# Attention layers: transposes placed beside the value products, a 32-bit causal mask, and the second layer's v computed as rows of the k projection

### Which function is being tuned?

```python
# layer 0: 16 heads of 16, rope on q and k, causal
scores = einsum('bhqd,bhkd->bhqk', q, k) * scale
scores = where(causal, scores, finfo(float32).min)
ex = exp(scores - max(scores, -1)); attn = ex / (sum(ex, -1) + 1e-08)
o = einsum('bhqk,bhkd->bhqd', attn, v);  out = o @ w_out.T + b_out

# layer 1: 16 query heads, one k and one v of width 16, no mask
q = x @ Wq + bq;  k = x @ Wk + bk;  v = x @ Wv + bv
scores = einsum('bhqd,bkd->bhqk', q, k) * scale
out = einsum('bhqk,bkd->bhqd', softmax(scores), v) @ Wo + bo
```

### What was edited?

Three things change. First, the transposes of x, of the row maxima and of the raw outputs move from the end of the step to the place right behind the value products ("sums"); in the first layer one exponent score followed there, in the second two maxima and one exponent score. Second, the mask and the unit matrix that adds it are F32R instead of BF16. Third, in the second layer the weights of v are put beside those of k with 16 empty columns between them, so that the k projection gives 48 rows, of which 32 to 47 are v with its bias; in step 4 of the next batch four transposes bring these rows to the tokens' partitions, and VectorE copies them without adding a bias. The separate weights and biases of v of the second layer are gone.

```diff
+    VROW = 2 * HD
+    KV = VROW + HD
...
-        kf = sb("k_projected", [P, 2, S]) if causal else sb("k_projected", [HD, S])
+        kf = sb("k_projected", [P, 2, S]) if causal else sb("k_projected", [KV, S])
...
-        QKC = 2 * D if causal else D + HD
+        QKC = 2 * D if causal else D + KV
...
-            mask = sb("causal_mask", [P, P], BF16)
-            ident16 = sb("identity_16", [P, P], BF16)
+            mask = sb("causal_mask", [P, P], F32R)
+            unit = sb("unit", [P, P], F32R)
...
-                                    mm = pe.matmul(m_ps[:, m_bank(part), col + qb * P:col + w], ident16[:], mask[:],
+                                    mm = pe.matmul(m_ps[:, m_bank(part), col + qb * P:col + w], unit[:], mask[:],
                                                    start=False, stop=True)
...
+                        def turns():
+
+                            if not causal and s == V_AT[0] and exists(b + 1):
+                                pe.wait_ge(qk_evac, (b + 2) * NQ)
+                                ps = bank("x0", (v_evac, b + 2))
+                                for t in range(TB):
+                                    mm = pe.transpose(ps[:, t * HD:(t + 1) * HD], kf[VROW:VROW + HD, t * P:(t + 1) * P],
+                                                      ident[VROW:VROW + HD, VROW:VROW + HD])
+                                mm.then_inc(v_made, 1)
+
+                            if s in XT_AT and exists(b + 2):
+                                c = XT_AT.index(s)
+                                pe.wait_ge(xn_landed, (b + 3) * DMA)
+                                ps = bank("x0", (xt_split, (b + 2) * KC + c + 1))
+                                for t in range(TB):
+                                    mm = pe.transpose(ps[:, t * P:(t + 1) * P], xn[:, t, c * P:(c + 1) * P], ident[:])
+                                mm.then_inc(xt_turned, 1)
+
+                            if s % GH == MAX_AT:
+                                bt, gt = (b, g + 1) if g + 1 < GROUPS else (b + 1, 0)
+                                if exists(bt):
+                                    pe.wait_ge(m_reduced, (bt * H + gt * GH + GH) * NM)
+                                    ps = bank("x1", (mx_split, bt * GROUPS + gt + 1))
+                                    pe.transpose(ps[0:GH * TB, 0:P], mx[:, gt * GH * TB:(gt + 1) * GH * TB],
+                                                 ident[:]).then_inc(mx_turned, 1)
+
+                            if s % GH == 2:
+                                bt, gt = (b, g - 2) if g >= 2 else (b - 1, g + 2)
+                                if exists(bt):
+                                    G = bt * GROUPS + gt
+                                    pe.wait_ge(o_evac, G + 1)
+                                    ps = bank("x1", (o_normed, G + 1))
+                                    for t in range(TB):
+                                        mm = pe.transpose(ps[:, t * P:(t + 1) * P], osb[:, t * P:(t + 1) * P], ident[:])
+                                    mm.then_inc(o_turned, 1)
...
                         for step in TURNS:
                             if step == "sums":
                                 sums()
+                                turns()
                             elif step[0] == "max":
                                 row_scores(step[1])
                             else:
                                 exp_scores(step[1])
 
-                        if s in V_AT[:NV] and exists(b + 1):
+                        if causal and s in V_AT[:NV] and exists(b + 1):
...
-                        if s in XT_AT and exists(b + 2):
-                            c = XT_AT.index(s)
-                            pe.wait_ge(xn_landed, (b + 3) * DMA)
-                            ps = bank("x0", (xt_split, (b + 2) * KC + c + 1))
-                            for t in range(TB):
-                                mm = pe.transpose(ps[:, t * P:(t + 1) * P], xn[:, t, c * P:(c + 1) * P], ident[:])
-                            mm.then_inc(xt_turned, 1)
...
-                            n = P if causal or i < 2 else HD
+                            n = P if causal or i < 2 else KV
...
-                        if s % GH == MAX_AT:
-                            bt, gt = (b, g + 1) if g + 1 < GROUPS else (b + 1, 0)
-                            if exists(bt):
-                                pe.wait_ge(m_reduced, (bt * H + gt * GH + GH) * NM)
-                                ps = bank("x1", (mx_split, bt * GROUPS + gt + 1))
-                                pe.transpose(ps[0:GH * TB, 0:P], mx[:, gt * GH * TB:(gt + 1) * GH * TB],
-                                             ident[:]).then_inc(mx_turned, 1)
-
-                        if s % GH == 2:
-                            bt, gt = (b, g - 2) if g >= 2 else (b - 1, g + 2)
-                            if exists(bt):
-                                G = bt * GROUPS + gt
-                                pe.wait_ge(o_evac, G + 1)
-                                ps = bank("x1", (o_normed, G + 1))
-                                for t in range(TB):
-                                    mm = pe.transpose(ps[:, t * P:(t + 1) * P], osb[:, t * P:(t + 1) * P], ident[:])
-                                mm.then_inc(o_turned, 1)
...
-                            at(act, v_made, (b + 2) * NV)
+                            at(act, *((v_made, (b + 2) * NV) if causal else (qk_made, (b + 2) * NQ)))
...
+                                at(act, v_made, b + 2)
+                                dst, n = kf[:], KV
...
-                            bias = spread(bv[:], [[0, n], [HD, KVH], [1, HD]])
-                            dve.tensor_tensor(dst, src, bias, ALU.add).then_inc(v_evac, 1)
+                            if causal:
+                                bias = spread(bv[:], [[0, n], [HD, KVH], [1, HD]])
+                                dve.tensor_tensor(dst, src, bias, ALU.add).then_inc(v_evac, 1)
+                            else:
+                                dve.tensor_copy(dst, src).then_inc(v_evac, 1)
...
+    gap = np.zeros((D, HD), np.float32)
+    a["l1_wqk"] = chunks(np.concatenate([f["L1_attn_Wq"][:, order], f["L1_attn_Wk"][:, one_head], gap, f["L1_attn_Wv"]], 1))
...
```

More of the change, by code:

```diff
@@ L218, in attention_layer @@
         ident = sb("identity", [P, P])
-        QKC = 2 * D if causal else D + HD
+        QKC = 2 * D if causal else D + KV
         wqk = [sb(f"w_qk_{p}", [P, KC, QKC], F32R) for p in ("hi", "lo")]
-        wv = [sb(f"w_v_{p}", [P, KC, VC], F32R) for p in ("hi", "lo")]
         wo = [sb(f"w_o_{p}", [P, KC, D], F32R) for p in ("hi", "lo")]
         bqk = sb("b_qk", [P, NQ])
-        bv = sb("b_v", [P, VC])
         if causal:
+            wv = [sb(f"w_v_{p}", [P, KC, VC], F32R) for p in ("hi", "lo")]
+            bv = sb("b_v", [P, VC])
             prods = sb("rope_products", [P, 4, S])
@@ L269, in attention_layer @@
             (w_qkv[0], *[w.rearrange("p c n -> p (c n)") for w in wqk]),
-            (w_qkv[1], *[w.rearrange("p c n -> p (c n)") for w in wv]),
+            *([(w_qkv[1], *[w.rearrange("p c n -> p (c n)") for w in wv])] if causal else []),
             (w_out, *[w.rearrange("p c n -> p (c n)") for w in wo]),
-        ], stage, [(ident[:], ident_in), (bqk[:], b_qkv[0]), (bv[:], b_qkv[1]), (bo[:], b_out),
-                   *([(cs[:], tables[0])] if causal else [])], const_landed)
+        ], stage, [(ident[:], ident_in), (bqk[:], b_qkv[0]), (bo[:], b_out),
+                   *([(cs[:], tables[0]), (bv[:], b_qkv[1])] if causal else [])], const_landed)
         def x_start(b):
@@ L486, in body @@
                                 at(act, ks_landed, (b + 1) * 3 * DMA)
-                                act.activation(k_parts[:, 0], kf[:], ACT.Copy).then_inc(k_hi, 1)
+                                act.activation(k_parts[:, 0], kf[0:HD], ACT.Copy).then_inc(k_hi, 1)
                         if s in XT_AT and exists(b + 2):
@@ L522, in body @@
                                 at(act, k_split, b + 2)
-                                dst, n = kf[:], HD
+                                at(act, v_made, b + 2)
+                                dst, n = kf[:], KV
                             act.activation(dst, x0_ps[0:n, 0, :], ACT.Identity, bias=bqk[0:n, i:i + 1]).then_inc(qk_evac, 1)
@@ L591, in other_work @@
                         if qb >= (2 if causal else 3) and s == 3 and exists(b + 1):
-                            lo_part(k_parts, rot if causal else kf, k_hi, k_split)
+                            lo_part(k_parts, rot if causal else kf[0:HD], k_hi, k_split)
                         if qb == 1 and s in OT_AT and exists(b - 1):
@@ L666, in _ @@
                 if causal:
-                    pool.memset(ident16[:], 1.0)
-                    pool.memset(mask[:], 0.0).then_inc(const_made, 1)
+                    pool.memset(unit[:].bitcast(F32), 1.0)
+                    pool.memset(mask[:].bitcast(F32), 0.0).then_inc(const_made, 1)
```

(10 more changed lines are left out.)

### Where does the old version spend its time?

How to read it: one execution, slowest core, us unless ns; L and a number is a source line. 1 busy time by engine, 2 the same in 40 slices (tenths; PEclk the granted TensorE clock), 3 DMA queues, 4 the chain that set the end, 5 groups by cost and what they waited for, 6 DMA issues and landing times. The chain is left out here.

```text
span 3669.4 us, 60922 instructions
## 1 busy us (share of the span) xinstructions
PE 3002.7 (82%) x19480; PEld 2149.4 (59%) x19480; DVE 2216.7 (60%) x5286; ACT 1842.6 (50%) x3454; POOL 1552.5 (42%) x1721
## 2 busy tenths in 40 slices
PE   5999999999966564399999319999999999996575
PEld 3666666666655454399999314555555555555464
DVE  4676766676744343444444547777777777774465
ACT  2555555555632231266666325666565565662144
POOL 5364545454436666388888520011011011013456
PEclk8999999999977777699999658999999999995588
DMA  4556565655425554488888972222222222213432
GB/s 108 108 120 108 120 108 119 108 120 108 91 92 173 170 174 163 125 143 144 142 145 145 234 218 46 67 66 60 68 63 58 72 63 56 68 42 132 142 98 87
DMA packets 297166, 410.23 MB, mean 112 GB/s; under 512 B 37534, under 2 KB 243871, under 8 KB 287648
## 3 DMA queue, kind: packets, MB, share of 16 engines
q1 hardware_dynamic: 238880, 317.43, 36.3%
q0 software_dynamic: 57984, 88.91, 12.1%
HBM read 214.31 MB, written 189.27 MB: 110 GB/s over the span
## 5 line engine op out<-in xcount | busy, mean ns | idle before, releaser
L467 ACT ACTIVATE l_probs<-l_ps_exp 128x512 f32<-128x512 f32 (+1 forms) x1792 | 958.7, 568 | 711.8 <-PE l_ps_exp L340 701.0
L317 PE MATMUL l_ps_max<-l_k_stack,l_q_stack 126*128 126x512 f32 (+3 forms) x2048 | 776.0, 409 | 66.4 <-DMA l_k_stack<-l_k_stacked 24.9
L641 DVE TENSOR_REDUCE l_row_max<-l_ps_max 128x1 f32<-128x512 f32 x1024 | 683.4, 686 | 239.1 <-PE l_ps_max L317 217.3
L340 PE MATMUL l_ps_exp<-l_q_stack,l_k_stack 128*128 128x512 f32 (+3 forms) x2048 | 733.0, 400 | 10.3 <-ACT l_probs L467 9.9
L317 PEld LDWEIGHTS l_ps_max<-l_k_stack,l_q_stack 126*128 126x128 f32 x2048 | 400.6, 197 | 366.5 <-DVE l_row_max L641 249.4
L364 PE MATMUL l_ps_o<-l_probs,l_v_ones 128*32 128x512 f32 (+3 forms) x4096 | 477.1, 539 | 19.2 <-POOL l_probs L690 9.9
L340 PEld LDWEIGHTS l_ps_exp<-l_q_stack,l_k_stack 128*128 128x128 f32 x2048 | 380.0, 196 | 186.1 <-ACT l_probs L467 95.1
L717 POOL TENSOR_TENSOR l_x_residual<-l_x_residual,l_b_out 128x1024 f32<-128x1024 f32 x32 | 76.1, 2379 | 758.3 <-DMA l_x_residual<-x 758.3
L1735 POOL DMA_INDIRECT e_sorted_rows<-e_x_rows,e_positions x256 | 268.6, 1049 | 166.3 <-issue 142.2
L690 POOL TENSOR_SCALAR_AFFINE_SELECT l_probs<-l_probs 128x384 f32<-128x384 f32 (+1 forms) x512 | 196.9, 410 | 317.6 <-ACT l_probs L467 317.4
L2050 POOL DMA_INDIRECT e_sum<-e_y_tile,e_x_tile x181 | 280.5, 1550 | 66.1 <-issue 50.4
(11 more groups left out here) (313 smaller groups left out, 7022.0 us busy)
## 6 DMA issues: line engine op xcount, KB each, us to landing
l_q_stack<-l_q_stacked SPq DMA_DIRECT2D x384, 128.0 KB, 4.5
e_x_tile<-e_sorted_rows SPq DMA_DIRECT2D x272, 138.0 KB
l_q_stacked<-l_q_parts SPq DMA_DIRECT2D x32, 1024.0 KB, 5.3
l_k_stack<-l_k_stacked SPq DMA_DIRECT2D x192, 128.0 KB, 6.1
l_x_to_turn<-x SPq DMA_DIRECT2D x32, 512.0 KB, 5.9
l_k_stacked<-l_k_parts SPq DMA_DIRECT2D x16, 1024.0 KB, 5.2
l_x_residual<-x SPq DMA_DIRECT2D x32, 512.0 KB, 5.7
x<-l_y_out SPq DMA_DIRECT2D x32, 512.0 KB, 4.6
```

What stands on the lines that cost most here:

```text
L317: mm = pe.matmul(m_ps[:, m_bank(part), col:col + w], qs[0:MAX_ROW, hm, qb * P:(qb + 1) * P], kr, start=True, stop=not causal)
L340: mm = pe.matmul(e_ps[:, e_bank(s, bk), col:col + w], kr, qs[:, s, q0:S], start=True, stop=True)
L467: act.activation(probs[:, g % 2, j, c * S:c * S + width[c]], e_ps[:, e_bank(s, c), 0:width[c]], ACT.Exp, scale=SCALE).then_inc(e_exped, 1)
L641: dve.tensor_reduce(col, m_ps[:, m_bank(part), :], AX.X, ALU.max).then_inc(m_reduced, 1)
```

### How long did it take before?

| | |
|---|---|
| median of 3 runs | 3654.15 us (3651.32 to 3655.94) |
| profiled execution, its own time | 3671.12 us |
| its span | 3669.4 us |
| mean granted TensorE clock | 0.895 |
| TensorE busy | 3002.7 us (82%) |
| TensorE weight loads busy | 2149.4 us (59%) |
| VectorE busy | 2216.7 us (60%) |
| ScalarE busy | 1842.6 us (50%) |
| GpSimd busy | 1552.5 us (42%) |

### Faster or slower?

| | before | after |
|---|---|---|
| median | 3655.86 us (3651.32 to 3662.66, 10 runs) | 3643.98 us (3638.19 to 3650.19, 10 runs) |
| span of the profiled execution | 3669.4 us | 3640.0 us |
| mean granted TensorE clock | 0.895 | 0.908 |

The account below looks back on a forecast made before the run. TensorE was taken to bound both layers, in the second together with VectorE's maxima. Terms of 33 + 16 + 54 - 40 gave 63 us less: 3591 us, between 3545 and 3640, with 0.86 on faster by over 0.2%.

Parts of the forecast that it names:

- The mask's term, 33 us: First layer: the 32-bit mask saves two format restarts a step, net 0.13 us over 256 steps, 33 us.
- The strongest way to the other side: Mask weights cost 0.1 us in 1024 products, clock drop stays, turns starve VectorE 4 us a batch: about 3705 us; slower 0.08.
- The first layer's bound: First layer: TensorE bounds it; in the second layer it shares that role with VectorE's maxima.
- The moved turns in the first layer, 16 us: First layer: ten turns a batch beside 32-bit value products each save about one format change, 0.1 us; 160 turns, 16 us.
- 54 us gone and 40 given back: Second layer: four transposes replace v's 24 products, 54 us gone; moved turns delay VectorE about 2.5 us a batch, 40 back.
- the 0.25 that the forecast assumed: Second layer: a turn moved between two maxima delays VectorE by an estimated 0.25 us of its 0.60.

### Why was the prediction wrong?

The forecast was 3591 us, from 3545 to 3640; measured were 3643.98. The direction was right and the gain a fifth of the forecast. Nearly the whole miss lies in the first layer, where 49 us had been forecast and some 3 to 4 came. In what follows a batch is one of the 16 sequences, a turn is a transpose of x, of the row maxima or of the raw outputs, and the mask counts as 32-bit or BF16 together with the unit matrix that adds it.

**Main cause of the measured outcome.** Nearly all of the gain comes from the second layer: v as rows of the k projection took 3.2 us off a batch there (69.0 to 65.8 us), and the turns beside the value products gave 2.2 back (to 67.97 us). From the first output store of that layer to its last it is 969.4 us before, 924.8 with the turns at the end of the step, 953.8 as changed; in the first layer it is 846.4 before and 843.8 as changed. These traces add up to 18 us, the medians to 12; the difference is not explained. With the turns put back at the end of the step in both layers the kernel took 3607.66 us, 0.987 of before.

**The mask's term, 33 us, the step that failed.** The forecast took 0.18 us off every step of the first layer for two changes of format, 0.09 us each, and gave back some 0.05 for the weights of the mask products. Measured, from start to start on TensorE with the turns at the end of the step, the exponent's scores gained 1.0 us a batch, 0.06 a step, and the masks with their scores lost 0.9, 0.06 a step: the next start comes 0.11 us after the first 32-bit mask product of a step and 0.06 after the second, instead of 0.04. The gain was a third of what was assumed, the loss a little more. The 0.09 us were not all a matter of format: without mask products the 512-column score was followed by the next start after 0.24 us, behind a 32-bit mask after 0.28, behind one in BF16 after 0.32. With everything else as changed and the mask in BF16 again, a batch of the first layer took 59.98 us, the same as with the 32-bit mask. The strongest way to the other side had named this, that the mask's weights are not hidden, at 0.1 us for each of 1024; it was true at 0.06 us a step. Its sum of 3705 us does not follow from its terms, which by an estimate come to about 3720: 102 us for the masks and 64 for the turns, less 46 and 16 for the formats and 38 for v without the clock.

A 32-bit product with few columns can be followed by the next start after 0.11 us whether 16 columns move (24 products for v in 2.60 us) or 128 (the first mask of a step), which points to its weights of 128 columns. The Trainium skill's page "TensorE: Matmul & The Clock Gate", section "LDWEIGHTS (loading the stationary operand)", puts the time of a load at the columns over 1.2 GHz, by an estimate from that page 107 ns for 128. The distance of these starts agrees; the weight loads that the trace records for the 32-bit mask products are longer, 192 ns on average. The same page's section "Weight-path perf modes — Fast Weight Load (FWL) and DoubleRow" keeps the fast form for types other than FP32; the trace agrees in that the recorded weight load was 98 ns for the BF16 mask products, half of the 192 ns.

**The first layer's bound, the premise under that step.** The forecast said that TensorE bounds both layers; it was busy for 470.84 of 500 us in the first. There TensorE's own order was not all that set the batch. With all 64 mask products of a batch left out, some 7 us of TensorE's order, the batch fell by 1.2 us only, from 60.0 to 58.8; TensorE then waited in four batches 8.8 us for VectorE's maxima, where it had waited 4.3, 6.9 for GpSimd (3.7), and 6.6 for the transfer of the k stack, the stacked k operand of the scores (2.9). Part of the loss was the clock, granted at 0.97 instead of 1.00 there, which costs at most 1.7 us a batch by an estimate from the 13.6 of 235.2 us at 0.50. With the mask products left out in three steps ahead of that transfer its wait grew from 0.7 to 1.6 us a batch, and the batch to 61.5 us, with a clock of 0.50 once a batch. So the waits of about 1 us a batch in the profile before, for the maxima and for the k stack, are taken here as the visible end of loops that run nearly as long as TensorE's own order; how long these loops are was not measured.

**The moved turns in the first layer, 16 us.** At most 0.3 us a batch was seen, 60.25 to 59.98 with the mask in BF16: 4 us. One change of format less is real: behind a turn a mask followed its first score after 0.15 us, now after 0.06, and with the mask in BF16 the scores and masks together gained 1.0 us a batch, as the forecast had it. But most of that was lost again. The turns of x found their bank not yet emptied, 2.8 us in four batches where it had been 0.8, and when these were put back most of that time came up again as a wait for the k stack (4.2 us instead of 2.9). Where the rest went was not traced.

**The second layer, 54 us gone and 40 given back.** Both terms held in kind, and in size within a quarter or so: 3.2 us a batch gone, 51 us if all 16 batches gain it and 44.6 from the layer's first store to its last, and 2.2 given back, 35 and 29.0 us. The 24 products became 0.35 us, the clock behind them stayed at 1.00, and the turns held back VectorE's maxima: with them at the end of the step VectorE waited 54.2 us for scores from 2360 to 2700 us, beside the value products 63.7. The two turns of x were half of the loss, since they also wait for VectorE to empty their bank, 2.9 us in three batches: with these alone put back a batch took 66.85 us. The other eight carry 1.1 us, 0.14 each, less than the 0.25 that the forecast assumed.

### What carries over to other kernels?

A turn or any other filler belongs where its engine waits for another one anyway, not where it keeps that other one from its next piece: turns that did so cost 2.2 us a batch in the second layer here, and the changes of format that they saved in the first brought 0.3 at most. Before pricing what TensorE saves, take a large piece of its work out, see whether the clock stays, and look at what its last small waits hang on: busy for 94% of a stretch is no proof that it alone sets the period. A small operand in a narrow format may be cheap because of its weights, so count the distance to the next start, not the product's own duration.

### What did the runs show that was not expected?

- Leaving out work made the kernel slower. Without the mask products of three steps it took 1.0013 of before, where the changed kernel took 0.9966, and a batch 61.5 us instead of 60.0. A wait of 1.6 us a batch for a transfer, where it had been 0.7, was followed by a granted clock of 0.50 (1.2 GHz) once in every batch. The Trainium skill's page "TensorE: Matmul & The Clock Gate", section "HAM oscillation — how this bites in real kernels", tells of the same chain, a transfer's wait and then a slow clock each time round; the run agrees, with its clock of 0.50 right behind the wait.
- TensorE can lose its clock without a pause: in the kernel before it ran without one through 24 products of 16 columns, 2.60 us, and the clock was 0.50 in a window 2 us behind them. Without these products it was 1.00 from 2420 to 2760 us, where it had been 0.97.
